# Output product, second norm and routing of two tiles at a time inside the attention units; last expert by slot tiles

## What was changed

The eight chunks are now two tiles each. Chunks 0 to 6 go one each into units 10 to 16 (numbered from 1), each as soon as both of its head groups' context is there, and their four TensorE jobs take places in the ring of wide slots; chunk 7 follows all attention. The normalising of the rows moves from VectorE to ScalarE, the sum `x + x2` from GpSimd to VectorE, the power and the scatter go between GpSimd's row sums. The last expert makes its second product by tiles of slots (128 rows by 256 columns) instead of transposed, with its bias added beforehand, so that its rows need no transposes back. The small ranking tensors move to another place in the same buffer.

```diff
+        CHUNKS = tuple((c, c + 2) for c in range(0, T, 2))
+        ENDS = len(CHUNKS) - 1
+        HOST = UNITS - ENDS
+        STAGES = ("wo", "x2", "stats", "shift", "norm", "turn", "keep", "router", "rank", "pos", "slots")
+        HOSTED = dict(zip(STAGES, (17, 18, 28, 30, 31, 33, 34, 36, 38, 42, 45)))
+        HOSTED_LAST = dict(zip(STAGES, (14, 15, 16, 18, 19, 21, 22, 24, 25, 27, 28)))
+        POW_SUM, SCATTER_SUM = 8, 7
+        X12_STEPS = (20, 22, 24, 29, 31)
+        def stage_step(c, stage):
+            if c == ENDS:
+                return STEPS * UNITS + 100 + STAGES.index(stage)
+            return STEPS * (HOST + c) + (HOSTED_LAST if c == ENDS - 1 else HOSTED)[stage]
+        def chunks_at(st, stage):
+            return [c for c in range(ENDS) if stage_step(c, stage) == st]
+        def tiles_of(c):
+            return range(*CHUNKS[c])
+        def wide_of(c):
+            return CHUNKS[c][1] - CHUNKS[c][0]
+        RING = sorted([(max(-1, STEPS * (u - 1) + RING_STEPS[k]) if u > 0 else -1, 0, u, k)
+                       for u in range(UNITS) for k in range(SLOTS_A_UNIT)]
+                      + [(stage_step(c, stage), 1 + i, c, -1)
+                         for c in range(len(CHUNKS)) for i, stage in enumerate(("wo", "turn", "router", "pos"))])
...
+        def slot_of(kind, i, k=-1):
+            return wide[[item[1:] for item in RING].index((kind, i, k)) % 2]
...
-        CHUNKS = ((0, 4), (4, 8), (8, 12), (12, 14), (14, 16))
-        WO_STEP, STATS_STEP, NORM_STEP, TURN_STEP, ROUTER_STEP, TOP_STEP, POS_STEP, SLOT_STEP = 1, 4, 6, 9, 11, 12, 14, 16
-        STRIDE = 9
...
-                sp.wait_ge(x12_pool, CHUNKS[ENDS][0])
-                sp.wait_ge(x12_dve, wide_of(ENDS))
+                sp.wait_ge(x12_dve, T)
...
             for u in range(UNITS - 1):
                 for i in range(1, len(SUM_KT)):
+                    if i == POW_SUM and u >= HOST:
+                        inv_std(*CHUNKS[u - HOST])
+                    if i == SCATTER_SUM and u > HOST:
+                        scatter(u - HOST - 1)
...
-            def make_x12(c):
-                pool.wait_ge(normed, CHUNKS[c][1])
-                for t in tiles_of(c):
-                    nc.gpsimd.tensor_tensor(X[:, t, :], X[:, t, :], Z[:, t, :], ALU.add).then_inc(x12_pool, 1)
-            def scatter(c):
-                pool.wait_ge(slots_made, c + 1)
-                pool.wait_ge(normed, CHUNKS[c][1])
-                for t in tiles_of(c):
-                    pool.indirect_dma_start(moe_in[:, :], bass.IndirectOffsetOnAxis(ap=slot_s[:, t:t + 1], axis=0),
-                                            N2[:, t, :], None, bounds_check=SLOTS, oob_is_err=False).then_inc(scattered[c], 16)
-            pool.wait_ge(moe_zeroed, 64)
-            inv_std(*CHUNKS[0])
-            for c in range(ENDS):
-                make_x12(c)
-                inv_std(*CHUNKS[c + 1])
-                scatter(c)
+            scatter(ENDS - 2)
+            inv_std(*CHUNKS[ENDS - 1])
+            scatter(ENDS - 1)
+            inv_std(*CHUNKS[ENDS])
             scatter(ENDS)
...
+            def make_wo(c):
+                slot = slot_of(WO, c)
+                pe.wait_ge(ctx_kept, UNITS // 2 + c + 1)
+                pe.wait_ge(*slot_reader(WO, c))
+                for j, t in enumerate(tiles_of(c)):
+                    for k in range(KT):
+                        ins = mm(slot[:, j * BANK:j * BANK + D], xT[:, k, t * P:(t + 1) * P], wqkvo[:, 3, k, :],
+                                 start=(k == 0), stop=(k == KT - 1))
+                ins.then_inc(wo_done, 2)
...
+            def make_last_rows():
+                e = EXPERTS - 1
+                pe.wait_ge(f2_kept, 2 * e)
+                for i, r in enumerate(tile_rows):
+                    for f in range(FT):
+                        pe.wait_ge(hid_hi, e * FT + f + 1)
+                        pe.wait_ge(hid_lo, e * FT + f + 1)
+                        for n, (a, b) in enumerate(PARTS):
+                            ins = mm(LAST_BANK[i][0:r, 0:D], hid[e % 2][:, a, f, i * P:i * P + r], w2_of[e % 2][:, b, f, :],
+                                     start=(f == 0 and n == 0), stop=(f == FT - 1 and n == 2))
+                    ins.then_inc(last_f2, 1)
...
+            def norm_x2(c):
+                act.wait_ge(shift2_made, c + 1)
+                for t in tiles_of(c):
+                    A(N2[:, t, :], Z[:, t, :], ACT.Identity, bias=shift[:, 0, t:t + 1], scale=rstd[:, 0, t:t + 1]).then_inc(normed, 1)
...
-                if st == LAST - STEPS:
-                    await_slots()
                 weigh_at(st)
-                stages(st)
...
+                for c in chunks_at(st, "x2"):
+                    sum_x2(c)
+                for _, kind, i, k in ring_at(st):
+                    if kind == MAXIMA:
+                        read_max(i, k)
+                    elif kind == ROUTER:
+                        read_logits(i)
+                    elif kind == POS:
+                        read_pos(i)
                 if st >= DIVIDE_STEP and (st - DIVIDE_STEP) % STEPS == 0 and (st - DIVIDE_STEP) // STEPS < UNITS - 1:
                     divide_ctx((st - DIVIDE_STEP) // STEPS, 1)
+                for c in chunks_at(st, "stats"):
+                    stats_x2(c)
+                for c in chunks_at(st, "shift"):
+                    shift_x2(c)
+                for c in chunks_at(st, "rank"):
+                    rank(c)
+                for c in chunks_at(st, "slots"):
+                    give_slots(c)
                 for i in range(1, len(SUM_LAST)):
                     if SUM_LAST_STEPS[i - 1] == st - (LAST - STEPS):
                         sum_probs(i)
-                for stage, first in ((sum_x2, STATS_STEP), (norm_x2, NORM_STEP), (rank, TOP_STEP), (give_slots, SLOT_STEP)):
-                    if stage_of(st, first) is not None:
-                        stage(stage_of(st, first))
+                for c, first in enumerate(X12_STEPS):
+                    if first == st - (LAST - STEPS):
+                        finish_x12(c)
...
             for q in range(4):
                 weight_lo(0, q)
             x_lo(0)
+            for c in range(len(X12_STEPS), len(CHUNKS)):
+                finish_x12(c)
...
+                if e + 1 == EXPERTS:
+                    dve.wait_ge(experts_b_in, 32 * EXPERTS + 16)
+                    dve.wait_ge(xs_in[e % 2], 32 * (e // 2 + 1))
+                    for i, r in enumerate(tile_rows):
+                        v.tensor_tensor(xslot[e % 2][0:r, i, 0:D], xslot[e % 2][0:r, i, 0:D], b2_last[0:r, :],
+                                        ALU.add).then_inc(slots_biased, 1)
+                    continue
...
-                keep_y(EXPERTS - 1, i)
+            dve.wait_ge(y_out[(EXPERTS - 1) % 2], 16 * 4 * ((EXPERTS - 1) // 2))
+            for i, r in enumerate(tile_rows):
+                e = EXPERTS - 1
+                dve.wait_ge(slots_biased, i + 1)
+                dve.wait_ge(last_f2, i + 1)
+                v.scalar_tensor_tensor(out=yrow[e % 2][0:r, i, :], in0=LAST_BANK[i][0:r, 0:D], scalar=1.0 / WSCALE,
+                                       in1=xslot[e % 2][0:r, i, 0:D], op0=ALU.mult, op1=ALU.add).then_inc(y_kept, 1)
```

More of the change, by code:

```diff
@@ L114, in gnn_moe_kernel @@
         ln2 = sb("ln2", [P, 2, KT])
+        b2_last = sb("b2_last", [P, D])
         gamma64 = sb("gamma64", [P, KT])
@@ L270, in gnn_moe_kernel @@
         slots_made = sem("slots_made")
-        scattered = [sem(f"scattered{i}") for i in range(5)]
+        scattered = [sem(f"scattered{i}") for i in range(T // 2)]
         w_in = [sem(f"w_in{i}") for i in range(2)]
@@ L285, in gnn_moe_kernel @@
         f2_kept = sem("f2_kept")
+        last_f2 = sem("last_f2")
+        slots_biased = sem("slots_biased")
         y_turned = sem("y_turned")
@@ new lines, in tiles_of @@
+        def tiles_of(c):
[6 more added lines that the diff above has]
+                         for c in range(len(CHUNKS)) for i, stage in enumerate(("wo", "turn", "router", "pos"))])
+        MAXIMA, WO, TURN, ROUTER, POS = range(5)
@@ new lines, in ring_at, with slot_reader @@
+        def ring_at(st):
+            return [item for item in RING if item[0] == st]
+        def slot_of(kind, i, k=-1):
+            return wide[[item[1:] for item in RING].index((kind, i, k)) % 2]
+        def slot_reader(kind, i, k=-1):
+            n = [item[1:] for item in RING].index((kind, i, k)) - 2
+            if n < 0:
+                return None
+            _, kind, i, k = RING[n]
+            if kind == MAXIMA:
+                return (max_read, ITEMS * i + k + 1) if k < ITEMS else (max_placed, i + 1)
+            if kind == WO:
+                return (x2_made, 2 * (i + 1))
+            if kind == TURN:
+                return (turned_kept, 16 + KT * (i + 1))
+            return (lg_read, i + 1) if kind == ROUTER else (pos_read, 2 * (i + 1))
@@ L397, in side_jobs @@
             return [job for j, job in enumerate(SIDE_JOBS) if SIDE_AT[j] == k]
```

(121 more changed lines are left out.)

48 lines of the change are left out of this document (21 added, 27 removed).

## The computation

```python
x = x + gnn(layernorm(x), adj)
h = layernorm(layernorm(x)) ;  q, k, v = h @ wq + bq, h @ wk + bk, h @ wv + bv     # 8 heads
ctx = softmax(q @ k.T / sqrt(32)) @ v
x2 = layernorm(x) + ctx @ wo + bo
h2 = layernorm(x2)
top2 = top_k(softmax(h2 @ router_w + router_b), 2)
for i in range(8):                       # capacity 410 each
    sel = first 410 tokens that chose expert i
    out[sel] = gelu(h2[sel] @ w1[i] + b1[i]) @ w2[i] + b2[i]    # a later expert overwrites
result = x + x2 + out
```

## The kernel as it stood

| what | value |
|---|---|
| median of 3 runs (lowest to highest) | 913.82 us (912.57 to 922.91) |
| profiled execution: own time, span | 914.64 us, 912.9 us |
| TensorE clock granted, mean | 0.955 of full |
| PE, DVE, ACT, POOL busy | 91%, 72%, 63%, 55% |

### Profiler output for the unedited kernel

The page is one execution under the profiler, slowest core; times in us unless marked ns, Lnnn a source line. Parts: engine busy times, 40 slices in busy tenths (PEclk is TensorE's granted clock), DMA queues, the critical chain, the costliest instruction groups (busy, mean ns, idle before and its releaser), DMA issues.

```text
span 912.9 us, 18563 instructions
## 1 busy us (share of the span) xinstructions
PE 828.5 (91%) x7366; PEld 474.6 (52%) x7366; DVE 654.2 (72%) x1072; ACT 577.6 (63%) x1033; POOL 503.6 (55%) x316
## 2 busy tenths in 40 slices
PE   4888999999999999999999999999878539999994
PEld 3677888785444444444444444444535225555552
DVE  6766678768668888888888888888553646677661
ACT  2464659668767767677767766777422228886880
POOL 2205010113868999999999999999523445211122
PEclk9999999999979999999999999999879659999997
DMA  6999729200650000000020000000000348554410
GB/s 161 178 207 186 103 52 287 52 1 3 142 135 2 1 2 2 1 2 2 1 93 2 2 1 2 1 1 2 1 15 27 122 139 296 190 158 142 138 39 26
DMA packets 86313, 66.66 MB, mean 73 GB/s; under 512 B 51180, under 2 KB 78919, under 8 KB 86228
## 3 DMA queue, kind: packets, MB, share of 16 engines
q1 hardware_dynamic: 79540, 51.32, 21.7%
q0 software_dynamic: 5248, 14.16, 6.9%
q10 hardware_dynamic: 1440, 0.01, 0.1%
HBM read 44.54 MB, written 16.39 MB: 67 GB/s over the span
## 4 chain that ended last, share of the span: by engine, by line
PE 74%; issue 6%; DVE 4%; DMA 4%; SPq 4%; POOL 4%; ACT 3%; POOLq 0%; ACTq 0%; DVEq 0%
PE B L919 15%; PE B L933 14%; PE wide L902 8%; PE wide L1101 8%; PE B L1115 7%; PE wide L798 6%; PE B L795 4%; PE B L939 4%; SPq L461 4%; DMA R<-R 2%; PE B L852 2%; POOL XI L683 1%; DMA R<-in_adj_dram 1%; POOL moe_in L689 1%; PE wide L1076 1%
## 5 line engine op out<-in xcount | busy, mean ns | idle before, releaser
L1367 ACT ACTIVATE R<-B 128x512 f32<-128x512 f32 x512 | 275.3, 599 | 144.6 <-PE B L919 87.2
L1655 DVE TENSOR_REDUCE mx<-wide 128x2 f32<-128x1024 f32 x256 | 303.9, 1222 | 74.8 <-PE wide L902 73.1
L676 POOL TENSOR_TENSOR scratch<-scratch,R 128x1024 f32<-128x1024 f32 x135 | 318.5, 2359 | 18.3 <-ACT R L1367 8.9
L919 PE MATMUL B<-R 97*128 97x256 f16 x1024 | 160.3, 279 | 0.0
L933 PE MATMUL B<-R 128*32 128x256 f32 x2048 | 151.0, 394 | 0.3 <-ACT R L1367 0.3
L919 PEld LDWEIGHTS B<-R 97*128 97x128 f16 x1024 | 79.6, 99 | 101.1 <-ACT R L1367 49.7
L798 PE MATMUL wide<-R,scratch 128*128 128x257 f16 x768 | 127.2, 275 | 0.0
L795 PE MATMUL B<-R 128*128 128x258 f16 x512 | 98.9, 275 | 10.2 <-DVE scratch L1514 5.0
L712 POOL DMA_INDIRECT out_dram<-R x32 | 30.7, 959 | 109.0 <-DVE R L1793 101.7
L798 PEld LDWEIGHTS wide<-R,scratch 128*128 128x128 f16 x768 | 75.4, 98 | 10.1
L933 PEld LDWEIGHTS B<-R 128*32 128x32 f32 x2048 | 48.5, 109 | 59.9 <-ACT R L1367 32.5
(11 more groups left out here) (178 smaller groups left out, 1098.0 us busy)
## 6 DMA issues: line engine op xcount, KB each, us to landing
R<-in_L_ffn_w_dram SPq DMA_DIRECT2D x16, 1024.0 KB, 7.3
R<-in_adj_dram POOLq DMA_DIRECT2D x16, 512.0 KB, 10.8
moe_x<-blank SPq DMA_DIRECT2D x1, 3212.5 KB
moe_in<-blank SPq DMA_DIRECT2D x1, 3200.0 KB
R<-moe_x SPq DMA_DIRECT2D x8, 385.5 KB
R<-scratch SPq DMA_DIRECT2D x24, 128.0 KB, 2.3
T<-moe_in SPq DMA_DIRECT2D x8, 384.0 KB
XI<-in_x_dram SPq DMA_DIRECT2D x4, 512.0 KB, 8.2
```

What stands on the lines that cost most here:

```text
L676: nc.gpsimd.tensor_tensor(p_sum[:, u % 2], PT[:, SUM_KT[0] % PTK, :] if i == 1 else p_sum[:, u % 2], PT[:, SUM_KT[i] % PTK, :], ALU.add).t ...
L919: ins = mm(B[SCORE_BANK[m % 3]][:, j * UQ:(j + 1) * UQ], k_stack[0:HROWS + 1, h, kt * P:(kt + 1) * P], q_stack[0:HROWS + 1, h, c * UQ:(c + ...
L1367: A(PT[:, kt % PTK, pair * 2 * UQ:(pair + 1) * 2 * UQ], B[SCORE_BANK[m % 3]], ACT.Exp, scale=SCALE).then_inc(p_made, 1)
L1655: v.tensor_reduce(mx[:, :, :].rearrange("p (r j q) a -> p r q a j", r=2, j=2)[:, k // 8, k // 4 % 2, k % 4, :], slot_of(u, k)[:, :].rearra ...
```

## Forecast, written ahead of the run

Full TensorE was taken to bound steady units, the chain of end stages the last unit, and three engines passing 25.6 us the hosted ones. 913.8 - 50 + 21 - 3 + 2 gave 884 us, range 868 to 899.

## Timing with the edit

Slower: a run takes 2.8% more time than it did.

The changed kernel takes 943.89 us (median of 4 runs, 938.2 to 946.19) against 913.2 us (912.01 to 922.91): ratio 1.0285, 95% interval 1.0227 to 1.0342. It is slower; the forecast was 884 us.

What follows compares the result with a forecast made beforehand.

Steps and rivals of the forecast that it cites:

- the price of a pair of tiles on VectorE: In the units hosting a pair, VectorE gets 5 us more a pair, so its 21.3 us a unit becomes over 26.
- A hosted unit at 28 to 30 us, 21 us given back in all: Six earlier attention units each take a pair; three engines pass 25.6 us, costing 6 times 3.5 us.
- The last unit at 35 us, 50 us saved: Last attention unit, 84.9 us before, loses six of seven pairs; about 26 us, 4 of chain and 5 of tail remain.
- The last expert by slot tiles, 3 us saved: The last expert's 14.1 us tail loses transposes and three of four scatters, but its product has more columns: 3 us saved.
- The late sums of x and x2, 2 us lost: Late sums on VectorE delay the token table that the first expert's rows wait for: 2 us lost.
- The strongest rival: Ring jobs wait on the stages before the maxima, stopping scores and exponentials: 9 us a hosted unit, 917 us; slower overall 0.03.

## Review

### Why the prediction was wrong

**The main cause.** The change was forecast at 884 us, 3% faster, and came out slower (943.9 against 913.2 us, ratio 1.0285). In each of the six hosted units, that is the attention units 10 to 15, which take a pair of tiles besides their own work, VectorE's small instructions wait for GpSimd's row-sum additions of 2.36 us. An instruction of 0.17 us became one of up to 2.33 us. The waits were 7.0 us in a whole hosted unit and 37.4 us over the six. With every form that waits replaced in the changed kernel (its part of the routing left out) and the additions kept, the whole hosted units fell from between 36.4 and 38.9 us to 28.9 us, and the ratio to the kernel before from 1.0285 to 0.9704. With the additions left out instead (and with them the right softmax denominators) and all of VectorE's instructions kept, the unit was 28.9 us too and the ratio 0.9807. The difference between the ratios 1.0285 and 0.9704, 5.8% of 913 us, is 53 us, more than the whole loss.

**The step that failed** is the price of a pair of tiles on VectorE: 5 us a pair, by which its 21.3 us a unit were to become over 26. The 5 us was read from a stretch of the kernel before in which GpSimd had finished its row sums. The work itself was sized well: with no waits VectorE was busy 24.7 to 25.7 us, a little under the forecast. But in the units the pair met an engine busy 24 of 25.6 us, nearly all of it with additions, and VectorE's busy time became 32.6 us. Durations were carried from a place where the neighbour made few and short additions to one where it was nearly full of long ones. The sign was there before: in that stretch two comparisons of 0.19 us took 0.62 and 0.66 us beside GpSimd additions of 0.7 us.

**Where the miss lies.** Of the 60 us between forecast and measurement about 44 lie in units 10 to 15 (65 us added, 21 forecast), 10 between unit 16 and the experts (40 us saved, 50 forecast), 5 in the experts (7 us lost, 2 forecast) and 2 ahead of unit 10, where the kernels do the same.

**What the waits cost beyond themselves.** Seven microseconds of waits made the unit 7.5 to 10 us longer than 28.9, and the 37.4 us of the six units cost 46 us (217.2 against 171.2 us). The maxima of the next unit stand behind the waiting instructions in VectorE's order, and TensorE's job for the positions waited 4.9 us for the ranking and the maxima behind it. In a unit of 38.3 us TensorE was idle 5.9 us, and the same 305 instructions took it 32.4 instead of 28.9 us: its clock was granted at 0.87 to 0.91 of full where it read 1.00 in the two runs with units of 28.9 us. VectorE's idle time does not take such waits up: in the kernel before, one wait of 1.9 us in a unit in which VectorE idles 3.6 us made the unit 1.9 us longer, while six instructions of a form that does not wait made no difference (ratio 0.9972).

**A hosted unit at 28 to 30 us, 21 us given back in all.** Right for the kernel without waits: 28.9 us, of which TensorE was busy the whole, and 171 us for the six units against 152, so 19 us given back. In the changed kernel it was 65 us.

**The last unit at 35 us, 50 us saved.** From its first exponential to its last context it took 82.2 us before and 41.5 us after, so 41 us were saved. In the run with every waiting form replaced it took 35.6 us. No VectorE instruction waited for an addition in this unit itself; the difference goes with the clock, 0.80 against 1.00, at which the same 351 TensorE instructions took 38.6 against 31.4 us. The clock was at 0.50 from the unit's start to 718.0 us, behind a unit in which TensorE had idled 6.8 of 36.5 us; in the run without waits it had idled 0.04 of 28.3 us there. So the waits of the units ahead are the likely reason, by way of the clock; no run tried that alone.

**The last expert by slot tiles, 3 us saved.** Measured 2.7 us (22.5 to 19.9 us from the start of its second product).

**The late sums of x and x2, 2 us lost.** The mechanism was right and the size was off. The token table was written later, VectorE idled 4.4 us for its load in the second expert, and TensorE 4.25 us; with the first expert's first product slower as well (11.4 against 10.2 us, at a clock of 0.75 against 0.83), the experts' stretch grew by 7.2 us.

**The strongest rival** in the prediction was that TensorE's jobs wait on the chain of stages, with 9 us more a hosted unit and 917 us. A whole hosted unit grew by 11 to 13 us, and TensorE did wait 4.9 us at one such job, but because the instructions ahead of it had been lengthened: the same chain with all its hops stands in the runs at 28.9 us. Placing the positions' job four steps later cut TensorE's wait at it from 4.9 to 1.8 or 2.7 us, let a wait of 3.1 us come up at another job in four of five units, and gained nothing (ratio 1.0334). The prediction gave slower a chance of 3%.

**The port.** The Trainium skill, "SBUF — State Buffer", section "Who interferes with whom", says that VectorE shares one pair of SBUF ports with GpSimd as an exclusive lock: an instruction with two SBUF inputs waits for a GpSimd instruction that reads SBUF, so do copies, casts and scalar operations in a two-port mode, and a reduction never does. For the additions the traces agree. A two-input comparison took 2.33 us, a cast of two elements 2.20 us and a scalar operation 2.10 us where they met an addition, while 1.22 us reductions and 0.17 us instructions with one of their two inputs in PSUM ran beside additions unchanged.

### What to carry to other kernels

Before moving small VectorE work next to a busy GpSimd, list its forms: two SBUF inputs, cast and scalar operation each cost not their own 0.17 us but what is left of the addition that GpSimd is in, here up to 2.3 us, and idle time on VectorE does not absorb it if other engines follow its order. Take a duration only from a stretch in which the neighbours are as busy as they will be, or look for the same form in such a stretch; where a group's mean stands above the shortest of its shape, look at which ones were long and beside what. Where the work must move, change its form (one operand in PSUM, a reduction) or keep GpSimd's long additions away from it. Without the waits the changed kernel took 53 us less, 5.8% of the time before. The run that shows it leaves part of the routing out; no run here kept the whole routing in forms that do not wait.

### What the runs showed of the hardware

- A waiting VectorE instruction ended 0.02 to 0.03 us after the GpSimd addition did (565.35 against 565.33 us) in the changed kernel, and its record shows the wait as busy time, not as idle time before it. A view of idle time does not show it; a mean far over the same form's elsewhere does (1253 ns for the comparisons, which take about 170 without a wait).
- One SBUF input is no protection. The cast and the scalar operation of only two elements a partition waited 2.2 and 2.1 us; maxima over a row of 16 did not wait in the 24 cases that lay inside an addition.
- Not every GpSimd instruction held VectorE back. In the graph part of the changed kernel a VectorE instruction with two SBUF inputs (128x512) lay inside a GpSimd power of 8 elements a partition, recorded at 2.17 us, and took 0.69 us, its median being 0.68.
- The waits repeat from unit to unit, since the order repeats. Of three pairs of additions in each of six units two pairs stayed at 0.17 us an addition in the whole run, and the first addition of the pair between them took 2.08 us six times. Still, one unit does not speak for all: with the positions' job four steps later one hosted unit had 4.4 us of waits and the other whole ones 6.9 to 7.2 us. And a small shift of place can remove or add a wait: two instructions that were short in the changed kernel waited about 4 us together once those ahead of them were shortened.
